# Scan stage: residual summed by TensorE and copied by ScalarE, and the last rows normalised earlier

### What is the reference?

```python
x = x + _L1_attn_ref(_layernorm(x), ...)
# inside:
xz = in_proj(x_norm); x, z = xz[:, :512], xz[:, 512:]
x = silu(conv(x) + conv_b)
dt_lo, B, C = x_proj(x)
delta = softplus(dt_proj(dt_lo) + dt_proj_b)
# for each token t, 16 states for each of 512 channels:
h = h * exp(delta_t * A) + delta_t * B_t * x_t
y_t = sum(h * C_t)
out = out_proj((y + x * D) * silu(z))
```

### Which lines change?

TensorE adds x to the output products as one more product, with the identity matrix, for the chunks whose output is computed between scans. ScalarE then copies the bank to x, in place of VectorE's addition; its jobs "plus 1" and "log 0" move by one step. The last chunk's output stays as it was. Apart from that, VectorE's `normalise(3)` moves ahead of the first chunk's step sizes, and the transposes `turn(1)`, which free its buffer, move ahead of the products of these step sizes.

```diff
         ACT_JOBS = {...
-                    40: ("dbl", 0), ... 47: ("plus", 0), 48: ("dt", 3), 49: ("exp", 1), 51: ("plus", 1), 52: ("log", 0), ...
+                    34: ("out", 0), 40: ("dbl", 0), ... 47: ("plus", 0), 48: ("dt", 3), 49: ("exp", 1), 51: ("out", 1), 52: ("plus", 1), 53: ("log", 0), ...
-        DVE_JOBS = {32: ("history", 0), 34: ("out", 0), 49: ("t", 0), 52: ("out", 1), 53: ("t", 1), ...
+        DVE_JOBS = {32: ("history", 0), 49: ("t", 0), 53: ("t", 1), ...
...
-                def out_products(ch, i, t, bank):
+                def out_products(ch, i, t, bank, residual):
+                    if residual:
+                        pe.matmul(bank[:, t * D:(t + 1) * D], consts["ident"][:, :], x[:, ch * TB + 2 * i + t, :],
+                                  start=True, stop=False)
                     for c in range(C):
                         ins = pe.matmul(bank[:, t * D:(t + 1) * D], ys[:, c, (2 * i + t) * P:(2 * i + t + 1) * P],
-                                        wout[:, c, :], start=(c == 0), stop=(c == C - 1))
+                                        wout[:, c, :], start=(c == 0 and not residual), stop=(c == C - 1))
...
-                        out_products(ch - 1, which, int(again), bankX)
+                        out_products(ch - 1, which, int(again), bankX, True)
...
+                turn(1)
                 pe.wait_ge(s_w[W_DT], 16)
                 pe.wait_ge(s_dl, 1)
                 pe.wait_ge(s_ze, 2)
                 for c, bank in enumerate((bankY[3], psum[0], psum[1], bankY[0])):
                     steps_product(0, c, bank)
-                turn(1)
...
+                def out_to_x(ch, i):
+                    act.wait_ge(s_op, ch * 2 + i + 1)
+                    act.copy(x[:, ch * TB + 2 * i:ch * TB + 2 * i + 2, :],
+                             bankX.rearrange("p (t d) -> p t d", t=2)).then_inc(s_xa, 1)
...
+                normalise(3)
                 first_steps = (bankY[3], psum[0], psum[1], bankY[0])
                 for i in range(2):
                     first_positive(2 * i, first_steps[2 * i])
                     first_positive(2 * i + 1, first_steps[2 * i + 1])
                     first_rounding(i)
                     first_positive_less(i)
-                normalise(3)
...
-                    if what == "out":
-                        if ch:
-                            add_out(ch - 1, which, bankX)
```

More of the change, by code:

```diff
@@ L2091, in mamba @@
                     15: ("conv", 0), 20: ("conv", 1), 25: ("conv", 2), 30: ("conv", 3), 31: ("silu", 0),
-                    40: ("dbl", 0), 42: ("dt", 0), 43: ("mid", 0), 44: ("dt", 1), 45: ("exp", 0), 46: ("dt", 2),
-                    47: ("plus", 0), 48: ("dt", 3), 49: ("exp", 1), 51: ("plus", 1), 52: ("log", 0), 55: ("z", 0),
+                    34: ("out", 0), 40: ("dbl", 0), 42: ("dt", 0), 43: ("mid", 0), 44: ("dt", 1), 45: ("exp", 0), 46: ("dt", 2),
+                    47: ("plus", 0), 48: ("dt", 3), 49: ("exp", 1), 51: ("out", 1), 52: ("plus", 1), 53: ("log", 0), 55: ("z", 0),
                     56: ("log", 1), 58: ("z", 1), 61: ("z", 2), 63: ("z", 3)}
         POOL_JOBS = {42: ("left", 0), 45: ("low", 0), 51: ("q", 0), 53: ("q", 1), 56: ("q", 2), 58: ("q", 3)}
-        DVE_JOBS = {32: ("history", 0), 34: ("out", 0), 49: ("t", 0), 52: ("out", 1), 53: ("t", 1), 56: ("delta", 0),
+        DVE_JOBS = {32: ("history", 0), 49: ("t", 0), 53: ("t", 1), 56: ("delta", 0),
                     57: ("dx", 0), 61: ("delta", 1), 62: ("dx", 1)}
@@ L2373, in _ @@
                     for t in range(2):
-                        out_products(CHS - 1, i, t, psum[i])
+                        out_products(CHS - 1, i, t, psum[i], False)
             @block.scalar
@@ L2546, in _ @@
                         silus(ch, k)
+                    elif what == "out":
+                        if ch:
+                            out_to_x(ch - 1, which)
                     elif what is None or k == CHS:
@@ L2736, in _ @@
                     what, which = DVE_JOBS.get(j, (None, 0))
-                    if what == "out":
-                        if ch:
-                            add_out(ch - 1, which, bankX)
-                    elif what is None or k == CHS:
+                    if what is None or k == CHS:
                         pass
```

### Where does the old version spend its time?

How to read it: one execution, slowest core, us unless ns; L and a number is a source line. 1 busy time by engine, 2 the same in 40 slices (tenths; PEclk the granted TensorE clock), 3 DMA queues, 4 the chain that set the end, 5 groups by cost and what they waited for, 6 DMA issues and landing times. The chain is left out here.

```text
span 2390.2 us, 35525 instructions
## 1 busy us (share of the span) xinstructions
PE 2150.7 (90%) x11868; PEld 1643.6 (69%) x11868; DVE 1727.9 (72%) x3396; ACT 1124.4 (47%) x2208; POOL 1162.1 (49%) x1035
## 2 busy tenths in 40 slices
PE   6999879999999999999969999898897989877798
PEld 5778768888888888888857778687333334323587
DVE  6454467777776767776755553777899999998776
ACT  5333255555555555565534332432575546543431
POOL 2222365666565656665422222341277777766242
PEclk9999999999999999999989999999899989999899
DMA  3000100000000000000020000101011101010101
GB/s 111 1 1 1 46 18 1 4 12 10 1 7 10 10 1 1 1 1 2 1 76 1 1 1 1 36 21 30 23 38 33 37 28 39 32 36 22 36 21 36
DMA packets 35512, 46.94 MB, mean 20 GB/s; under 512 B 6833, under 2 KB 24497, under 8 KB 35330
## 3 DMA queue, kind: packets, MB, share of 16 engines
q1 hardware_dynamic: 35330, 44.65, 5.8%
HBM read 42.41 MB, written 2.23 MB: 19 GB/s over the span
## 5 line engine op out<-in xcount | busy, mean ns | idle before, releaser
L2198 POOL TENSOR_TENSOR mamba_state_times_C<-mamba_state,mamba_C_on_all 128x512 f32<-128x512 f32 x256 | 335.5, 1334 | 139.1 <-DVE mamba_state L2646 104.1
L1610 POOL TENSOR_SCALAR attn_prob<-attn_prob,attn_inv_row_sum,attn_step_gate 128x256 f32<-128x256 f32 (+7 forms) x256 | 210.5, 823 | 253.4 <-DVE attn_inv_row_sum L1932 251.2
L103 POOL TENSOR_TENSOR gffn_hiddenT_lo<-gffn_gate_up,gffn_hiddenT_hi 128x512 fp32r<-128x512 f32 x88 | 114.2, 1298 | 399.5 <-ACT gffn_hiddenT_hi L820 398.9
L1838 ACT CAST attn_probT_hi<-banks 128x512 fp32r<-128x512 f32 (+3 forms) x384 | 172.2, 484 | 234.9 <-PE banks L1727 234.9
L2266 PE MATMUL banks<-mamba_state_times_C,all_ident 128*128 128x512 f32 x512 | 263.2, 629 | 11.7 <-POOL mamba_state_times_C L2198 10.7
L2485 ACT ACTIVATE banks<-mamba_delta,mamba_A 128x512 f32<-128x512 f32 x244 | 168.1, 690 | 188.5 <-DVE mamba_state L2646 187.4
L103 DVE TENSOR_TENSOR attn_probT_lo<-banks,attn_probT_hi 128x512 fp32r<-128x512 f32 (+3 forms) x384 | 200.0, 548 | 59.0 <-ACT attn_probT_hi L1838 57.3
L1925 DVE TENSOR_REDUCE attn_row_max<-banks 128x1 f32<-128x256 f32 (+7 forms) x256 | 192.0, 750 | 65.7 <-PE banks L1718 62.8
L1830 ACT ACTIVATE attn_prob<-banks,attn_minus_max 128x256 f32<-128x256 f32 (+7 forms) x256 | 192.3, 751 | 39.2 <-DVE attn_minus_max L1927 38.6
L107 PE MATMUL banks<-attn_probT_hi,attn_v_hi 128*128 128x256 f32 (+1 forms) x640 | 184.6, 288 | 15.5 <-DVE attn_probT_lo L103 15.5
L2266 PEld LDWEIGHTS banks<-mamba_state_times_C,all_ident 128*128 128x128 f32 x512 | 97.9, 199 | 145.0 <-issue 91.3
(11 more groups left out here) (403 smaller groups left out, 6486.9 us busy)
## 6 DMA issues: line engine op xcount, KB each, us to landing
mamba_C_on_all<-mamba_C_rows SPq DMA_DIRECT2D x64, 256.0 KB, 3.1
rffn_w<-in_f_w SPq DMA_DIRECT2D x16, 256.0 KB, 2.8
gffn_raw_w<-in_f_gate_proj_w SPq DMA_DIRECT2D x2, 1408.0 KB, 6.5
gffn_raw_w<-in_f_up_proj_w SPq DMA_DIRECT2D x2, 1408.0 KB, 9.4
gffn_raw_w<-in_f_down_proj_w SPq DMA_DIRECT2D x2, 1408.0 KB, 7.2
all_x<-in_x SPq DMA_DIRECT2D x4, 512.0 KB, 11.1
attn_wq<-in_at_wq SPq DMA_DIRECT2D x4, 512.0 KB, 3.9
attn_wo<-in_at_wo SPq DMA_DIRECT2D x4, 512.0 KB, 4.0
```

The source lines that it names most:

```text
L103: return eng.tensor_tensor(lo, value, hi.bitcast(F32), ALU.subtract)
L1610: pl.tensor_scalar(pr, pr, rden[:, n:n + 1], step_gate[:, b, i, h:h + 1], ALU.mult, ALU.mult).then_inc(s_sp, 1)
L1838: act.copy(pT.hi[:, lo:lo + width, i % TB * P:(i % TB + 1) * P], turn[part % 2][:, 0:width * P].rearrange("p (j q) -> p j q", j=width)).th ...
L2198: pl.tensor_tensor(hc[:, g % HCR, :], h[:, g % HR, :], call[:, g // C % CB, :], ALU.mult).then_inc(s_hc, 1)
```

### How long did it take before?

| what | value |
|---|---|
| time, median of 3 runs | 2400.11 us (2400.08 to 2408.77) |
| profiled execution: own time, span | 2391.9 us, 2390.2 us |
| start of the scan stage, 1660 to 1709 us: busy PE, DVE, ACT | 36.69, 40.32, 27.16 us |
| chunk 0, 1709 to 1832 us: busy PE, DVE, ACT | 106.09, 119.20, 77.75 us |
| chunk 1, 1832 to 1956 us: busy PE, DVE, ACT | 111.94, 120.94, 66.93 us |
| chunk 2, 1956 to 2081 us: busy PE, DVE, ACT | 114.13, 121.79, 75.42 us |
| chunk 3, 2081 to 2210 us: busy PE, DVE, ACT | 95.39, 120.81, 48.36 us |
| granted TensorE clock, start and the four chunks | 0.73, 0.94, 0.92, 0.96, 0.93 |
| VectorE waits for ScalarE's decay, chunks 0 to 2 | 3.8, 2.6, 3.2 us |
| VectorE waits for output products before an addition to x | 0.2 us in chunk 1, 6.6 us behind the last scan |

### What was predicted before the run?

VectorE was taken to set the pace, busy over 120 of some 124 us in each middle chunk. 4.0 + 1.0 + 0.2 - 0.4 = 4.8 us off 2400.1 gave 2395.3 us, range 2390 to 2401.

### Faster or slower?

The kernel now needs 0.54% less time.

The changed kernel took 2389.84 us (median of 7, 2385.01 to 2392.06), the kernel before 2400.11 us (median of 7, 2394.14 to 2410.39). The ratio is 0.9946, with a 95% interval of 0.9924 to 0.9969, so 10.3 us less. Timed beside each other once more, in a later set, the two took 2392.31 and 2397.27 us: ratio 0.9971 (0.9953 to 0.9989). In that set one execution of the kernel before took 3498.68 us, at a mean granted clock of 0.553; it is slow throughout and left out of all ratios and counts here.

A forecast was written before the change was run, and what follows sets the result against it.

The forecast's parts named there:

- The start of the stage: Scan stage's start: normalising (1.37 us) and eight transposes move into waits of 3.26 and 2.08 us; 1.0 us off counted.
- The residual: Between scans: six additions of 0.674 us leave VectorE for ScalarE, 4.0 us off.
- The 0.2 us: Middle chunks of the scan: VectorE's waits for the output products, counted as 0.2 us off.
- The predicted cost of ScalarE's copy: Step 34: the copy of 0.6 us makes step 36's decay 0.3 us late, in one or two places; 0.4 us lost.
- TensorE's share: Twelve identity products over six places, about 0.24 us each, 2.8 us in all, mostly hidden by the scans.
- The base: Kernel before at 2400.1 us, from which the summed 4.8 us were subtracted.
- The way to the other side: ScalarE waits or copies late; VectorE stalls 1.5 us at six places, 9.0 against 5.0 us: 2404 us; slower by over 0.5%: 0.04.

### Why was the prediction wrong: the start was sized too small, and a sum of trace terms was taken off a median?

The prediction said 2395.3 us, 4.8 us off, within 2390 to 2401 us. Measured were 2389.84 us, 10.3 us off, just outside. The direction was right. Its chance was spread on "within 0.5%"; the measured ratio, 0.9946, is just beyond that. Timed again, the changed kernel took 2392.31 us, 5.0 us off, inside both.

**What the change does, by the traces.** From the scan stage's first instruction on VectorE to the kernel's end, the changed kernel took 725.4 and 725.5 us in two profiled executions, the kernel before 727.6, 731.7 and 730.7 us in three, 730.0 us on average. That is 4.6 us less (2.1 to 6.3 us, by which executions are taken). The timed executions say somewhat less when equal clocks are compared: those with a mean granted clock of 0.964 took 2389.8 us with the change (median of 9) and 2393.2 us before (median of 5), those with 0.962 took 2394.0 (of 3) and 2397.2 us (of 15), so 3.1 to 3.4 us; this leaves out what the change gains by raising the clock itself. So the predicted sum, 4.8 us, was close to what the traces show as a whole, but by luck: its terms were off in both directions, and their errors cancelled.

- **The start of the stage: counted 1.0 us, measured 3.1 us. This step failed.** The prediction moved the last rows' normalising (1.37 us) out of VectorE's chain and said that TensorE's eight transposes fit into its wait of 2.08 us without delaying the products behind them. It put what this does to TensorE's clock at nothing: the length of those products, 7.06 us, was taken as given. They took 3.82 us in the changed kernel. Before, the granted clock fell to 0.50 for them, behind the wait; with the wait filled it stayed at 1.00 and fell only with the last of them. With the transposes moved alone, and VectorE's work untouched, the products began no earlier but took 4.09 us, and the first scan came 46.9 us after the stage's begin instead of 48.7: 1.8 us, from the clock. With normalising moved too, it came at 45.6 us in the changed kernel, but at 46.8 us in a kernel with only the start changed, where a half-clock stretch fell on later transposes and VectorE waited 1.29 us for TensorE. So the 1.37 us of normalising are worth between 0.1 and 1.3 us, by where the clock is low. The Trainium skill, page "TensorE: Matmul & The Clock Gate", section "What's actually happening", states that the gate has two levels, 1.2 and 2.4 GHz, and is set by how busy TensorE has been recently. By that rule filling the gap keeps the clock up, and the traces agree.
- **The first chunk: counted nothing, and it is as uncertain as the whole change is large.** No output product is in it, so the prediction left it out. It took 123.7 us with the change, against 121.3, 124.0 and 122.0 us before, and 119.6 us where only the start was changed. Where four projection rows of TensorE ran in 1.88 us the scan of step 10 waited 0.26 us for its decay, where they ran in 3.08 us it waited 1.63 us, and at 3.62 us, in the changed kernel, 3.06 us. Against the average of before the changed kernel lost 1.3 us here, but one execution of the kernel before has the same 3.62 us and a wait of 3.21 us, and the kernel with only the start changed runs the same code up to its 51st step. So the 1.3 us are the price of where a half-clock stretch falls, and that the change put it there isn't shown. Up to the end of this chunk the changed kernel took 169.4 us, the kernel with only the start changed 166.4, and the kernel before 170.0 to 172.7.
- **The residual: counted 4.0 us and 0.2 us, less 0.4 us, measured about 3.0 us on average.** The 0.2 us were a wait for output products in chunk 1 that only one of the three traces of before has. Six additions of 0.674 us did leave VectorE. Chunk 1 became 1.4 us shorter (126.3 against 127.6 to 127.8 us), chunk 3 1.2 us (111.7 against 112.9 us), and chunk 2 stayed at 124.6 us against two traces of before. In these two the scan of step 10 of chunk 2 waited 1.96 us for its decay; in the changed kernel it waited 3.12 us, behind a projection that took 3.62 instead of 3.22 us as more of it fell into half clock. The third trace of before has that wait too (3.19 us), and its chunk 2 is 125.9 us, 1.3 us longer than the changed kernel's. So where the waits are alike, the three chunks became 1.4, 1.3 and 1.2 us shorter, 3.9 us, nearly the 4.0 counted. One scan of chunk 2 took 1.63 instead of 1.21 us, now that it overlaps a product of GpSimd. The predicted cost of ScalarE's copy, a decay that comes 0.3 us late, wasn't there: the decay ended 0.3 us before the scan ahead of it did. TensorE's share was misread: the eight rows that take 1.89 us are four products, so the twelve identity products take it 0.43 us each, 5.2 us in all and not 2.8; no wait of VectorE grew by it in the chunks' output steps. The copy took 0.586 us as estimated. The Trainium skill, page "VectorE: DVE Perf Modes", in its section on the TRN2 errata, gives 172 cycles plus one for each element at 1.2 GHz for a ScalarE instruction from PSUM to SBUF; an estimate from that is 0.57 us for 512 elements, and the trace agrees.
- **The base: this step failed as well.** The terms were read from the trace of one execution (2391.9 us) and subtracted from the median of others (2400.11 us), as if both had the same clock, and the range left too little room for what the clock does from one execution to the next. Executions of the kernel before range from 2391 to 2411 us, and their time follows the mean granted clock: 2392.18 us at 0.965, 2398.6 and 2397.2 us at 0.962, 2410.71 us at 0.953. Its median was 2400.11, 2398.01, 2397.27 and 2403.46 us in four groups. In a third profile of before, at 0.958, most of the additional time lay ahead of the scan stage (its begin came 6.5 us later), in code that is the same in both kernels. The first seven executions of the changed kernel all had 0.964 to 0.966. For the seven beside them no clock is on record, but five took over 2400 us, and in the later sets every execution over 2400 us had 0.961 or less. Timed again, three of twelve of the changed kernel had 0.960 or less, and the difference of the medians was 5.0 us instead of 10.3.

**The main cause.** By the traces the change is worth 4.6 us by itself: 3.1 us at the start (1.8 us of it because TensorE doesn't fall to half clock in a wait that is now filled) and about 3.0 us by the additions that left VectorE between scans, less 1.3 us by which its first chunk was longer than the average of before (what is left over lies behind the last scan and in the rounding). The start alone measured a ratio of 0.9973 (0.9959 to 0.9987), the residual moved alone 0.9977 (0.9960 to 0.9995). The rest of the first measured 10.3 us, over half of it, goes with a difference in how many executions had a low mean clock, and why they differed is open.

**What stays open.** In the later sets 29 of 62 executions of the kernel before had a mean clock of 0.960 or less; of the changed kernel it is 3 of 19 over both timings, and of the three kernels with a part of the change 8 of 36. With the change or a part of it such executions were rarer, 11 of 55, but also in the kernel with only the residual moved, whose start is as before (3 of 12), and not clearly so on the second of the two chips (7 of 24 against 10 of 22). Whether a change late in the kernel can make such executions rarer, though their additional half-clock stretches lay ahead of it in the one that was profiled, wasn't settled. Nor was a kernel tried whose chunk 0 keeps the clock up at the projections.

The way to the other side that the prediction named, ScalarE's copy coming late at six places for 1.5 us each, didn't happen. ScalarE did wait for TensorE, 6.4 us ahead of four copies, but it had the time. In the changed kernel VectorE's scans waited over 0.3 us only at steps 10, 18, 42 and 46 (and 0.4 us at the first step of chunk 3), and never behind a copy, which stand at steps 34 and 51.

### What carries over to other kernels?

Before costing a matmul from its row, look at the granted clock of its window: if TensorE idled just ahead of it and the clock there is 0.50, filling that gap with work that has to be done anyway can be worth more than the work it moves (here 1.8 us for eight transposes moved). Where two traces of one kernel differ by as much as the change is worth (here 727.6 to 731.7 us against 4.6 us), compare chunks whose waits are alike before saying what an instruction was worth: six additions gave back 3.0 us by the average, and 3.9 of 4.0 us where the waits were the same. And a forecast needs the spread of the executions' clocks in its range, as a median of a few executions moves with it (2397 to 2403 us for one kernel).

### What did the runs show of the hardware?

- At one and the same work, the time of an execution follows the mean granted TensorE clock closely: over 62 executions of the kernel before, from 0.953 to 0.965, the time goes from 2410.7 to 2392.2 us, 1.4 to 1.5 us for each 0.001.
- Half-clock stretches don't only slow TensorE. Through a chain of in-order engines (projection, copy on ScalarE, decay, scan on VectorE) a projection that took 1.7 us longer came with 2.8 us more waiting of VectorE (3.06 against 0.26 us), as the products behind it ran at half clock too.
- A scan whose decay comes from SBUF took 1.63 us where it overlapped the end of a product of GpSimd and 1.21 us where it didn't. The scan of step 34, beside such a product for its whole length, took 2.2 us in every chunk, but that of step 33, beside one as well, only 1.33 to 1.40 us, so the overlap alone doesn't set the length.
